# Second attention: transposing the probabilities by DMA in 16-bit planes, with scores three heads ahead

**Profile.** One profiled execution on the slowest core, in us unless ns is written; L12 is line 12 of the kernel. 1 busy time (PEld: TensorE's weight loads), 2 busy tenths in 40 slices (PEclk: granted clock), 3 DMA queues, 4 the chain that ended last, 5 costly groups with the idle time before them and its releaser, 6 DMA issues.

```text
span 1083.3 us, 16579 instructions
## 1 busy us (share of the span) xinstructions
PE 912.4 (84%) x5789; PEld 603.4 (56%) x5842; DVE 854.1 (79%) x1701; ACT 644.2 (59%) x1064; POOL 171.6 (16%) x291
## 2 busy tenths in 40 slices
PE   4687767778887887877896999999999999999765
PEld 3554223345454544444554777777777777777433
DVE  5545999999999998995653688788878887888696
ACT  0776666777867885883342555555555555665433
POOL 6530111101100110111231011111111111111022
PEclk9998556688988997898998999999999999999988
DMA  4400999999999997999003000000000000000000
GB/s 155 170 1 1 158 172 163 174 177 172 183 173 161 184 182 150 175 182 241 6 1 116 1 1 1 2 0 2 1 1 1 1 1 1 1 2 1 0 13 27
DMA packets 277682, 85.37 MB, mean 79 GB/s; under 512 B 266848, under 2 KB 274272, under 8 KB 277344
## 3 DMA queue, kind: packets, MB, share of 16 engines
q1 hardware_dynamic: 273712, 78.40, 38.6%
q10 hardware_dynamic: 3888, 5.91, 1.6%
HBM read 16.14 MB, written 1.05 MB: 16 GB/s over the span
## 4 chain that ended last, share of the span: by engine, by line
PE 50%; DVE 32%; issue 9%; ACT 5%; POOL 2%; DMA 1%; ACTq 0%; DVEq 0%; POOLq 0%; SPq 0%
DVE arena L1189 24%; PE PS L723 11%; PE PS L702 10%; PE PS L712 5%; PE PS L679 5%; PE PS L744 5%; PE PS L644 3%; ACT arena L843 2%; PE PS L690 2%; PE PS L499 2%; PE PS L543 1%; DMA arena<-in_x 1%; PE PS L571 1%; POOL arena L376 1%; PE PS L637 1%
## 5 line engine op out<-in xcount | busy, mean ns | idle before, releaser
L1189 DVE TENSOR_SCALAR_CACHE_REDUCE arena<-PS,arena 128x1024 f32<-128x1024 f32 x256 | 330.4, 1312 | 24.1 <-PE PS L499 7.8
L916 ACT ACTIVATE arena<-arena 128x2048 int16<-128x2048 f32 x128 | 256.3, 2002 | 100.6 <-POOL arena L317 100.0
L499 PE MATMUL PS<-arena 128*128 128x512 bf16 x463 | 177.9, 465 | 87.5 <-DVE arena L1189 82.9
L996 ACT ACTIVATE arena<-arena 128x512 f32<-128x512 f32 x128 | 92.6, 724 | 171.3 <-DVE arena L1344 171.1
L702 PE MATMUL PS<-arena 128*128 128x512 f32 x256 | 132.0, 597 | 0.0
L723 PE MATMUL PS<-arena 128*128 128x256 f32 x512 | 127.2, 390 | 1.5 <-ACT arena L1006 1.5
L499 PEld LDWEIGHTS PS<-arena 128*128 128x128 bf16 x512 | 34.5, 103 | 159.5 <-DVE arena L1189 149.6
L723 PEld LDWEIGHTS PS<-arena 128*128 128x128 f32 x512 | 92.5, 189 | 31.4 <-ACT arena L1006 20.3
L354 POOL TENSOR_TENSOR arena<-arena 128x2 f32<-128x2 f32 x64 | 44.5, 696 | 379.9 <-DVE arena L1328 379.9
L512 PEld LDWEIGHTS PS<-arena 128*128 128x128 f16 x2048 | 74.2, 100 | 46.3 <-issue 21.5
L1341 DVE SCALAR_TENSOR_TENSOR arena<-PS,arena 128x512 f32<-128x512 f32 x128 | 95.8, 749 | 1.8 <-POOL arena L354 0.8
(11 more groups left out here) (176 smaller groups left out, 1308.9 us busy)
## 6 DMA issues: line engine op xcount, KB each, us to landing
arena<-in_ctxT SPq DMA_DIRECT2D x4, 512.0 KB, 10.7
arena<-arena SPq DMA_TRANSPOSE x128, 4.5
arena<-in_Wq SPq DMA_DIRECT2D x1, 2048.0 KB, 7.6
arena<-in_Wo SPq DMA_DIRECT2D x1, 2048.0 KB, 13.7
arena<-in_x ACTq DMA_DIRECT2D x1, 1024.0 KB, 9.7
arena<-in_Wg SPq DMA_DIRECT2D x1, 1024.0 KB, 5.6
arena<-in_Wu SPq DMA_DIRECT2D x1, 1024.0 KB, 8.2
arena<-in_Wd SPq DMA_DIRECT2D x1, 1024.0 KB, 10.1
```

Source lines behind the costliest of these rows:

```text
L499: last = nc.tensor.matmul(bank(2 * half + n), QT[:, u, :], kT[:, (u % H0) // 2, half * 1024 + n * 512:half * 1024 + (n + 1) * 512], start= ...
L916: nc.scalar.activation(e16[:, u % 4, :], nS[:, u % 2, :], ACT.Exp, bias=nb1[:, u % 2:u % 2 + 1], scale=-1.0, accum_out=sA[:, u:u + 1]).the ...
L996: nc.scalar.activation(sE[:, j % 2, :], sS[:, j % 2, :], ACT.Exp, bias=st[:, 260 + j % 4:261 + j % 4], accum_out=st[:, 264 + j % 4:265 + j ...
L1189: V.tensor_scalar(nS[:, u % 2, half * 1024:(half + 1) * 1024], PS[:, 2 * half:2 * half + 2, :].rearrange("p a b -> p (a b)"), nsq[:, u:u + ...
```

**Timings so far.**

- median of the runs (lowest, highest): 1084.34 us (1081.33, 1085.77)
- profiled execution, its span: 1085.33 us, 1083.3 us
- 624 to 1040 us (416 us): busy TensorE, VectorE: 402.87, 334.35 us
- same stretch: busy ScalarE, GpSimd: 234.71, 44.25 us
- same stretch: granted TensorE clock, DMA share: 0.99, 0.00
- 90 to 530 us (first attention): granted clock, DMA share: 0.82, 0.91
- DMA transpose of 2048 columns (first attention), issue to landing: 4.5 us median
- chain, one head: scores of a unit, queries, projection, values: 0.86, 0.86, 0.87, 1.92 us
- VectorE scaling of a unit (L1351), reciprocal (L1350): 488 ns, 163 ns
- ScalarE PSUM copy of probabilities (L1006), of an output (L1015): 582 ns, 454 ns
- ScalarE two query copies (L987, L988), read of the sum (L996): 474, 468 ns, 186 ns
- GpSimd power on the queries' norm (L354): 696 ns

**Reference program.**

```python
x = x + tanh(g_xattn[0]) * L0_xattn(layernorm(x), ctx)     # 16 heads of 16, quantised, keys of all sequences
x = x + tanh(g_ffn[0])   * L0_ffn(layernorm(x))            # ternary weights
x = x + tanh(g_xattn[1]) * L1_xattn(layernorm(x), ctx, mask)
x = x + tanh(g_ffn[1])   * L1_ffn(layernorm(x))            # block floating-point inputs and weights

def L1_xattn(x, ctx, mask):          # NH = 16, NKV = 4, HD = 128
    q = rmsnorm((x @ Wq + bq).reshape(b, s, 16, 128)) * qn_w
    k = rmsnorm((ctx @ Wk + bk).reshape(b, se, 4, 128)) * kn_w
    v = (ctx @ Wv + bv).reshape(b, se, 4, 128)
    k, v = repeat(k, 4), repeat(v, 4)
    p = softmax(q @ k.T / sqrt(128) + mask)                # 256 x 512 for a head
    return (p @ v).reshape(b, s, 2048) @ Wo
```

**Modification.** The four transposes of a unit on TensorE and the copy from PSUM go. GpSimd instead copies the f32 probabilities, read as pairs of 16-bit halves, into two planes; one DMA transposes both planes as 1,024 columns; ScalarE puts the halves together again. There are three buffers for the planes on each side. The queries run one head and the scores one and a half heads further ahead. The values and the sums of the projection each get a second PSUM bank, the addition of a sequence's output to x moves into the next sequence, and the last block's down weights are loaded halfway, in the transposes' queue.

```diff
+        NP = 3
+        E_at = [raw_at + 5120, raw_at + 5632, on_at + NT * D]
+        T_at = [r2 + 9216, r2 + 9728, rows_at]
+        assert all(at % 8 == 0 for at in E_at + T_at), (E_at, T_at)
+        EP = [view(at, [2, SE], i16) for at in E_at]
+        EP_dma = [view(at, [2 * SE], i16) for at in E_at]
+        TP = [view(at, [2, SE], i16) for at in T_at]
+        TP_dma = [view(at, [2 * SE // P, P], i16) for at in T_at]
...
             sp.wait_ge(ct_y, NB)
-            flat = mx_raw.rearrange("p i c -> p (i c)")
-            for i, (w, k) in enumerate(((Wg_d, 8), (Wu_d, 8), (Wd_d, 2))):
-                sp.dma_start(flat[:, i * 2048:(i + 1) * 2048].rearrange("p (k d) -> p k d", k=k),
+            for i, w in enumerate((Wg_d, Wu_d)):
+                sp.dma_start(mx_flat[:, i * 2048:(i + 1) * 2048].rearrange("p (k d) -> p k d", k=8),
                              w.rearrange("(k p) d -> p k d", p=P)).then_inc(ld_mx, 16)
+            for j in range(NB * NJ):
+                if j == 2 * NJ:
+                    sp.wait_ge(mx_done, 6)
+                    sp.dma_start(mx_flat[:, 1024:3072].rearrange("p (k d) -> p k d", k=2),
+                                 Wd_d.rearrange("(k p) d -> p k d", p=P)).then_inc(ld_wd, 16)
+                sp.wait_ge(l_sp, j + 1)
+                if j >= NP:
+                    sp.wait_ge(l_pt, j - NP + 1)
+                sp.dma_start_transpose(TP_dma[j % NP], EP_dma[j % NP]).then_inc(pt_done[j % NP], 16)
...
+            def split(j):
+                if j >= NB * NJ:
+                    return
+                po.wait_ge(l_p, j + 1)
+                if j >= NP:
+                    po.wait_ge(pt_done[j % NP], 16 * (j // NP))
+                po.tensor_copy(EP[j % NP].rearrange("p i c -> p c i"),
+                               sE[:, j % 2, :].bitcast(i16).rearrange("p (c i) -> p c i", i=2)).then_inc(l_sp, 1)
+
             for n in range(3):
                 query_norm(n)
+            split(0)
+            split(1)
+            split(2)
+            query_norm(3)
+            split(3)
+            split(4)
             for n in range(NB * H1):
-                if n % H1 == 1 and n > H1:
+                split(2 * n + 5)
+                if n % H1 == 2 and n > H1:
                     input_norm(n // H1 - 1)
-                if n + 3 < NB * H1:
-                    query_norm(n + 3)
+                if n + 4 < NB * H1:
+                    query_norm(n + 4)
+                split(2 * n + 6)
...
-            def p_columns(j):
-                if j >= NU1:
-                    return
-                pe.wait_ge(l_p, j + 1)
-                if j >= 2:
-                    pe.wait_ge(l_pt, j - 1)
-                for k in range(SE // P):
-                    last = nc.tensor.transpose(bank(3 + j % 2)[:, k * P:(k + 1) * P], sE[:, j % 2, k * P:(k + 1) * P], idf)
-                last.then_inc(l_tp, 1)
-
             def values1(n):
 
                 pe.wait_ge(l_pt, 2 * n + 2)
-                if n:
-
-                    pe.wait_ge(l_o, n)
+                if n >= 2:
+
+                    pe.wait_ge(l_o, n - 1)
                 b, g = n // H1, n % H1 // 4
                 for k in range(SE // P):
-                    last = nc.tensor.matmul(bank(5)[:, 0:2 * P], v1[:, b * (SE // P) + k, g * HD1:(g + 1) * HD1], sP[n % 2][:, k, :],
+                    last = nc.tensor.matmul(bank(4 + n % 2)[:, 0:2 * P], v1[:, b * (SE // P) + k, g * HD1:(g + 1) * HD1], sP[n % 2][:, k, :],
...
-                if h == 0 and b:
-
-                    pe.wait_ge(y_used, 2 * b)
+                if h == 0 and b >= 2:
+
+                    pe.wait_ge(y_used, 2 * b - 2)
                 for a in range(2):
-                    nc.tensor.matmul(bank(6)[:, a * D:(a + 1) * D], oT1[:, n % 2, a * P:(a + 1) * P], Wo1[:, h, :],
+                    nc.tensor.matmul(bank(3 if b % 2 else 6)[:, a * D:(a + 1) * D], oT1[:, n % 2, a * P:(a + 1) * P], Wo1[:, h, :],
...
             query_squares(2)
             scores1(2)
-            p_columns(1)
+            queries(3)
+            query_squares(3)
+            scores1(3)
+            scores1(4)
+            scores1(5)
             for n in range(NH):
-                scores1(2 * n + 3)
-                queries(n + 3)
+                scores1(2 * n + 6)
+                queries(n + 4)
                 values1(n)
-                p_columns(2 * n + 2)
-                scores1(2 * n + 4)
-                query_squares(n + 3)
-                p_columns(2 * n + 3)
+                scores1(2 * n + 7)
+                query_squares(n + 4)
...
-                    act.wait_ge(l_tp, j - 1)
+                    act.wait_ge(l_sp, j - 1)
                 nc.scalar.activation(sE[:, j % 2, :], sS[:, j % 2, :], ACT.Exp, bias=st[:, 260 + j % 4:261 + j % 4],
                                      accum_out=st[:, 264 + j % 4:265 + j % 4]).then_inc(l_ex, 1)
 
-            def p_copy(j):
+            def join(j):
                 if j >= NU1:
                     return
                 n, a = j // 2, j % 2
-                act.wait_ge(l_tp, j + 1)
+                act.wait_ge(pt_done[j % NP], 16 * (j // NP + 1))
                 if n >= 2:
                     act.wait_ge(l_pv, n - 1)
-                nc.scalar.activation(sP[n % 2][:, :, a * P:(a + 1) * P], bank(3 + j % 2).rearrange("p (k n) -> p k n", k=SE // P),
-                                     ACT.Copy).then_inc(l_pt, 1)
+                nc.scalar.activation(sP_halves[n % 2][:, :, a * P:(a + 1) * P, :].rearrange("p k q i -> p i k q"),
+                                     TP[j % NP].rearrange("p i (k q) -> p i k q", k=SE // P), ACT.Copy).then_inc(l_pt, 1)
...
             exps1(1)
-            p_copy(0)
             exps1(2)
-            p_copy(1)
+            query_copies(3)
+            exps1(3)
+            join(0)
+            exps1(4)
+            join(1)
+            exps1(5)
+            join(2)
             for n in range(NH):
-                query_copies(n + 3)
-                exps1(2 * n + 3)
+                query_copies(n + 4)
+                exps1(2 * n + 6)
+                join(2 * n + 3)
                 o_copy(n)
-                p_copy(2 * n + 2)
-                exps1(2 * n + 4)
-                p_copy(2 * n + 3)
+                exps1(2 * n + 7)
+                join(2 * n + 4)
...
+            NI, NW, Y_AT = 8, 7 * NM // NB, 7
+
+            def outputs_added(b):
+                dve.wait_ge(l_wo, NJ * (b + 1))
+                for a in range(2):
+                    V.scalar_tensor_tensor(out=x[:, 2 * b + a, :], in0=bank(3 if b % 2 else 6)[:, a * D:(a + 1) * D], scalar=st[:, 6:7],
+                                           in1=x[:, 2 * b + a, :], op0=ALU.mult, op1=ALU.add).then_inc(y_used, 1)
+                dve.wait_ge(y_used, 2 * b + 2)
 
             for b in range(NB):
                 for j in range(NJ):
-                    if j < NI:
-                        if b:
-                            input_step(j, b - 1)
+                    if b == 0:
+                        if j == NI:
+                            dve.wait_ge(ld_mx, 32)
+                        if NI <= j < NI + NW:
+                            weight_step(j - NI, b)
+                    elif j < Y_AT:
+                        weight_step(j, b)
+                    elif j < Y_AT + NI:
+                        if j == Y_AT:
+                            outputs_added(b - 1)
+                        input_step(j - Y_AT, b - 1)
                     elif j < NI + NW:
-                        if b == 0 and j == NI:
-                            dve.wait_ge(ld_mx, 48)
                         weight_step(j - NI, b)
                     u = NJ * b + j
                     probabilities(u + 2)
                     if j % 2 == 1:
                         mean_squares(u // 2 + 3)
                     softmax_max(u + 3)
-                for a in range(2):
-                    dve.wait_ge(l_wo, NJ * (b + 1))
-                    V.scalar_tensor_tensor(out=x[:, 2 * b + a, :], in0=bank(6)[:, a * D:(a + 1) * D], scalar=st[:, 6:7], in1=x[:, 2 * b + a, :],
-                                           op0=ALU.mult, op1=ALU.add).then_inc(y_used, 1)
-                dve.wait_ge(y_used, 2 * b + 2)
                 dve.wait_ge(mx_done, (NM // NB) * (b + 1))
                 if b:
                     dve.wait_ge(f_qa, b)
+            outputs_added(NB - 1)
```

More of the change, by code:

```diff
@@ L77, in build_flamingo, with mx_raw, mx_q @@
         NM = 3 * 2048 // MC
-        mx_raw = view(raw_at, [NM, MC])
-        mx_q = view(raw_at, [NM, 2 * MC], bf16)
+        mx_flat = view(raw_at + 1024, [8 * MC])
+        def mx_raw(n):
+            return view(raw_at + 1024 + MC * (n if n < 8 else n - 6), [MC])
+        def mx_q(n):
+            return view(raw_at + (n * 256 if n < 4 else 1024 + 256 * (n - 4) if n < 8 else 4096 + 256 * (n - 8)), [MC], bf16)
         qa = view(take(NT * D // 2), [NT, D], bf16)
@@ L94, in build_flamingo @@
         NROW = D + 512
-        rows = view(take(NROW), [NROW])
```

(44 more changed lines are left out.)

**Outcome.** Slower: a run takes 31.3% more time than it did.

The changed kernel takes 1424.58 us (1419.71 to 1425.81) against 1084.88 us (1081.33 to 1085.77): ratio 1.3131, 95% interval 1.3088 to 1.3174. It is 340 us slower; 1063 us had been forecast.

The account below looks back on a forecast made before the run. An engine loop of 5.6 us, 5.9 with hand-overs, plus VectorE's quantisation steps, was to bound a head: about 0.45 us less per head, 29 us off, less some 8 us for filling and down weights, gives 1063 us (1035 to 1098).

Parts of the forecast that it names:

- TensorE's pace and what it saves: Second attention: dropping the transposes saves TensorE 0.93 us of a 6.64 us head, 60 us over 64 heads, leaving 5.71 us.
- The loop through the engines: Second attention: scores, multiply-add, maximum, exponential, join, output copy, projection, next scores take over at 5.6 us, 5.9 with hand-overs.
- The split: GpSimd's copy into two planes: bounded by 1.89 us, so with the 0.70 us power at most 4.5 us.
- The rival in the forecast: Split slow beside VectorE's scalings, 3 us or more: GpSimd 7 us a head, kernel about 1105 us; slower given 0.20.
- The join on ScalarE: ScalarE's 0.58 us PSUM copy becomes one of 1,024 16-bit elements, 1.02 us, bringing ScalarE from 4.4 to about 5.3 us.
- The longer filling: Filling of the pipeline, with the down weights' load ahead of transposes in one queue: some 8 us off the gain.
- The transposes by DMA: Half as long as the first attention's 4.5 us to landing, with about three units of time, so they hide.

**Why the prediction was wrong.**

**The main cause.** The change slows the second attention through two limits of nearly the same size, and lifting one leaves the other. The first is a loop through TensorE, VectorE and ScalarE, closed by one VectorE instruction that was left in its old place: 11.6 us for a head, where it was 6.67. The second is GpSimd's split, 4.74 us long, with VectorE instructions held up beside it: 11.9 us for a head. With the split walked plane by plane alone the kernel took 1405.1 us, with VectorE's mean square one unit later alone 1430.69 us, with both 1081.4 us, much as before (1084.06 us beside it, ratio 0.9967). The change itself took 1424.58 us.

**TensorE's pace and what it saves: right within about 2%.** The forecast had TensorE at 5.71 us for a head without the transposes. With both limits lifted it is busy 321.79 of 360 us at a granted clock of 1.00; at 6.52 us for a head that is 5.83 us of work for each.

**The loop through the engines: the step that failed.** The forecast named a loop of 5.6 us, with hand-overs 5.9: scores, scaling, maximum, exponential, join, output copy, projection. It took the maximum to follow its scores, and overlooked what stands ahead of it in VectorE's order: the mean square of the queries four heads on, whose squares TensorE issues behind the values of the head in work. The exponential that ScalarE runs ahead of the output copy is now three units further on, and its maximum is the one behind that mean square. That pulls queries, values, second scores and squares into the loop. One turn in the trace of the kernel with the plane-by-plane split goes from 1009.58 to 1020.96 us, 11.4 us, and the next takes 12.5. The copy on GpSimd has no part in that: cut to 2 words (0.19 us, leaving out the probabilities) it left the kernel at 1402.68 us. Moving VectorE's mean square behind that maximum, nothing else, took the kernel with the plane-by-plane split from 1405.1 to 1081.4 us, 324 us or 5.1 us for each of 64 heads.

**The clock is part of that price, and follows from it.** In the kernel with the plane-by-plane split the wait leaves TensorE idle for 4.07 us ahead of a projection, and the trace then shows a granted clock of 0.50 in place of 1.00. A projection took 2.08 us where it took 1.13 once the mean square was moved, the next pair of scores 1.45 to 1.71 in place of 0.86, the queries up to 1.71 in place of 0.86: 1.5 us of one head and 2.6 us of the next. Without this both turns, 11.4 and 12.5 us, would take some 9.85 us, an estimate from the same rows; so the loop alone, at the full clock, would still be far above 6.67 us. No run separates the two. The Trainium skill, in the section "What's actually happening" of "TensorE: Matmul & The Clock Gate", describes these two levels and puts the lower one after idle time. The trace agrees: 0.01 us busy in 4.00, then 0.50. The forecast had no term for it.

**The split: bounded from the wrong row, and large enough by itself.** The forecast took 1.89 us, a two-input operation on 1,024 contiguous 16-bit elements, as the most that a copy of so many could cost. It cost 4.74 us. The rival in the forecast named a slow split, but put the reason down to VectorE's scalings, gave it 7 us for a head and 1105 us. The slow split came, the reason and the price did not. The length is the walk's: written alternately to two planes it is 4.74 us, and written plane by plane, with the same elements in the same places, 1.04 us; a contiguous copy of as many elements is 1.04 us too. Why the alternate writes cost so much no run shows. With the mean square moved and the slow split left, the kernel took 1430.69 us. And the price is more than GpSimd's own 10.3 us for a head (two splits and a power of 0.84), since the waiting is on the other side: VectorE's quantisation steps that start during a split end about when it ends, a rounding step after 3.41 us where it takes 0.68, and the scaling for the next split stands behind them; VectorE was busy 624.42 of 650 us in that kernel. The Trainium skill, in section 8, "Key points", of the "GPSIMD Engine Reference", says that GpSimd shares its interfaces to SBUF with VectorE, and that they contend where a VectorE instruction runs in a two-port mode or has two inputs in SBUF. This trace agrees: the rounding step, with two such inputs, was held up, while the scaling from PSUM (0.74 us) and the maximum (0.69 us) ran beside a split at their usual length.

**The join on ScalarE, which puts the halves together: mis-sized.** 1.02 us was forecast and 1.34 measured. With two joins that is 0.6 us more of ScalarE's work for a head, and the one join in the loop that was forecast makes that loop 0.3 us longer. With the two limits gone a head takes 6.52 us, where about 6.2 had been reckoned, and the projection still waits 43.5 us in 390 for the output copy. The chain there goes in turn through ScalarE's join, TensorE and VectorE's steps, quantisation among them; how much of the 0.3 us each has, no run shows. So of what TensorE gave up, 0.93 us for a head, 0.15 us is left.

**The longer filling: there, at the end.** The forecast took off some 8 us for it and for the load of the down weights. With both limits lifted the scalings of the scores begin when they did (588.6 us, 588.7 before) and end 9.3 us earlier, but behind the last one the span has 76.6 us where it had 71.1, 5.5 us more. That leaves 3.8 us of the gain, and the joins waited for a DMA 0.9 us in all.

**The transposes by DMA: right that they hide, short in size.** Half of 4.5 us was forecast and 3.0 us measured to landing; the joins waited for them 6.6 us in the whole changed kernel.

**What to carry to other kernels.**

When a pipeline is run further ahead on some engines, go through the order of every engine, those whose code the change doesn't touch above all: for each instruction that now stands ahead of an output, ask what its producers stand behind. Here one unmoved line on VectorE cost 324 us, once the split was quick; with the slow split, moving it gained nothing (1430.69 us against 1424.58). And before concluding that a slow part isn't to blame because taking it out changes nothing, look in the trace that is left for a second limit, and lift both together: either fix alone moved this kernel by 20 us or less.

**What the runs showed of the hardware that had not been expected.**

- GpSimd's copy of 128 x 1,024 16-bit elements took 1.04 us contiguous, 1.04 us reading every second element and writing side by side, and 4.74 us reading side by side and writing alternately to two places 1,024 bytes apart. As 512 f32 elements the bytes took 0.61 us.
- A long GpSimd copy keeps its length (4.70 to 4.77 us in the changed kernel) beside VectorE, but some VectorE instructions wait for its end: the rounding step with two SBUF inputs took up to 3.43 us in the changed kernel against 0.68 us, the bit mask step of the quantisation, one SBUF input, up to 3.80 us against 0.42 us, and the scaling of the probabilities, one SBUF input, up to 4.19 us against 0.49 us.
- ScalarE's copy of 1,024 16-bit elements took 1.34 us from SBUF with alternate writes, against 1.02 us from PSUM with writes side by side; which of the two differences costs, no run shows.
